# Channel-major queries and one unit order per engine in the last two layers of a four-layer kernel

## The diff under test

The query projection takes the weights as the stationary operand, so queries come out with channels on partitions and tokens along the row, in bank bS[1], which held the first key block. The bias of the queries becomes a per-partition bias of the eviction on ScalarE. GpSimd rotates them on 64 partitions with a second table of cosines and sines. A is made as a column by four matmuls with one moving column each; that column is 1/norm, which kvp no longer carries. ScalarE copies A into SBUF and writes the high part of A * Q with A as a scale, VectorE the low part; the product `yb` and its transposes are gone. Key channels are reordered to match. Each engine has its own string of units.

```diff
-PATTERN_B = "GFYFKKGYFKFKKNNKFG"
+PATTERN_B = {
+    "tensor": "GGFKYFKFYKFKKNNKGF",
+    "scalar": "GGFKYFKFYKFKKNNKGF",
+    "vector": "GFYFGFYKKKKNKNGKFF",
+    "gpsimd": "GGGYYKKKKKKNNFFFFF",
+}
...
-        def phase_b(*streams):
-            assert {c: PATTERN_B.count(c) for c in B_SLOTS} == B_SLOTS
+        def phase_b(pattern, *streams):
+            assert {c: pattern.count(c) for c in B_SLOTS} == B_SLOTS
             stream = dict(zip(B_SLOTS, streams))
             for step in range(BATCHES + 3):
                 live = {c: stream[c](step - lag) for c, lag in LAGS_B.items() if 0 <= step - lag < BATCHES}
-                for c in PATTERN_B:
+                for c in pattern:
                     if c in live:
...
                 pool.wait_ge(b_qev, b + 1)
-                rot = v2(qb, NT)[:, :, 0:P].rearrange("p t (e j) -> p t e j", e=2)
-                t1, t2 = (u[:, :].rearrange("p (t e j) -> p t e j", t=NT, e=2) for u in (qt1, qt2))
-                cb = c1r[:, 0].rearrange("p t (o j) -> p t o j", o=1).broadcast_to([P, NT, 2, 64])
-                rotate(rot, t1, t2, rot, cb, c1r[:, 1], b_qrot, b + 1).then_inc(b_qr, 1)
+                half = P // 2
+                q, t1, t2 = (pairs(u)[0:half] for u in (qb, qt1, qt2))
+                cos, sin = (cs1t[0:half, i * S:(i + 1) * S] for i in range(2))
+                ops.tensor_tensor(t1, q, cos.rearrange("p (o n) -> p o n", o=1).broadcast_to([half, KD, S]), ALU.mult)
+                ops.tensor_tensor(t2[:, 0], q[:, 1], sin, ALU.mult)
+                ops.tensor_tensor(t2[:, 1], q[:, 0], sin, ALU.mult).then_inc(b_qrot, 1)
+                pool.wait_ge(b_qrot, b + 1)
+                ops.tensor_tensor(q[:, 0], t1[:, 0], t2[:, 0], ALU.subtract)
+                ops.tensor_tensor(q[:, 1], t1[:, 1], t2[:, 1], ALU.add).then_inc(b_qr, 1)
...
                 act.wait_ge(b_q, b + 1)
-                ops.activation(qb[:, :], bC[0], ACT.Copy).then_inc(b_qev, 1)
-                for _ in range(4):
-                    yield
+                if b >= 1:
+                    act.wait_ge(b_ylo, b)
+                else:
+                    act.wait_ge(c_in["b3"], 32)
+                for c in range(KD):
+                    ins = ops.activation(qb[:, c * S:(c + 1) * S], bS[1][:, c * S:(c + 1) * S], ACT.Identity,
+                                         bias=cs1t[:, 2 * S + c:2 * S + c + 1])
+                ins.then_inc(b_qev, 1)
+                for _ in range(3):
+                    yield
+                act.wait_ge(b_A, b + 1)
+                ops.activation(a_col[:, :], bS[1][:, 0:KD], ACT.Copy).then_inc(b_a, 1)
+                yield
 
             def mix(b):
-                transposed(yT_hi[:, :])
+                act.wait_ge(b_qr, b + 1)
+                act.wait_ge(b_a, b + 1)
+                for c in range(KD):
+                    ops.activation(yT_hi[:, c * S:(c + 1) * S], qb[:, c * S:(c + 1) * S], ACT.Copy, scale=a_col[:, c:c + 1]).then_inc(b_yhi, 1)
...
-                dve.wait_ge(b_krn, b + 1)
-                for t in range(NT):
-                    kv = v2(kvs, NT)[:, t, :]
-                    ops.scalar_tensor_tensor(out=v2(kvp, NT)[:, t, :], in0=kv[:, 0:D], scalar=krn[:, t:t + 1], in1=kv[:, D:2 * D],
-                                             op0=ALU.mult, op1=ALU.mult).then_inc(b_kvp, 1)
-                yield
-                dve.wait_ge(b_A, b + 1)
-                dve.wait_ge(b_qr, b + 1)
-                ops.tensor_tensor(v2(yb, NT), v2(qb, NT), bS[1][:, 0:D].rearrange("p (o n) -> p o n", o=1).broadcast_to([P, NT, D]),
-                                  ALU.mult).then_inc(b_y, 1)
+                kv = v2(kvs, NT)
+                ops.tensor_tensor(v2(kvp, NT), kv[:, :, 0:D], kv[:, :, D:2 * D], ALU.mult).then_inc(b_kvp, 1)
+                yield
                 yield
 
             def mix(b):
                 x = xB[b]
-                transposed(yT_hi[:, :], yT_lo[:, :])
+                for c in range(KD):
+                    h = slice(c * S, (c + 1) * S)
+                    dve.wait_ge(b_yhi, at(b, KD, c + 1))
+                    ins = ops.scalar_tensor_tensor(out=yT_lo[:, h], in0=qb[:, h], scalar=a_col[:, c:c + 1], in1=yT_hi[:, h].bitcast(F32),
+                                                   op0=ALU.mult, op1=ALU.subtract)
+                ins.then_inc(b_ylo, 1)
...
+            def over_tokens(buf, k):
+                return buf[:, :].rearrange("p (t k n) -> p k t n", t=NT, k=KD)[:, k]
 
             turns = itertools.count(1)
             turn = {}
@@ -1730,31 +1758,42 @@
                     if t == 0:
                         pe.wait_ge(t_lo, turn["G", b])
                         if b >= 1:
-                            pe.wait_ge(b_y, b)
+                            pe.wait_ge(b_a, b)
                     exact_b((bS[1], bC[1])[t], cT_hi, cT_lo, t, O_WIN, 3 * D, D, 3 * D, 0).then_inc(b_kv, 1)
                     yield
-                small(b_qev, b + 1)
-                for t in range(NT):
-                    ins = exact_b(bC[0][:, t * D:(t + 1) * D], cT_hi, cT_lo, t, O_WIN, 3 * D, 0, D, 0)
+                pe.wait_ge(b_ssq, at(b, NT, 1))
+                for c in range(KD):
+                    ps = bS[1][:, c * S:(c + 1) * S]
+                    for k in range(KD):
+                        wh, wl = (wB(w, O_WIN, k, 3 * D, c * P, (c + 1) * P) for w in (wb_hi, wb_lo))
+                        xh, xl = (over_tokens(v, k) for v in (cT_hi, cT_lo))
+                        nc.tensor.matmul(ps, wh, xh, start=k == 0, stop=False)
+                        nc.tensor.matmul(ps, wh, xl, start=False, stop=False)
+                        ins = nc.tensor.matmul(ps, wl, xh, start=False, stop=k == KD - 1)
                 ins.then_inc(b_q, 1)
                 yield
                 yield
                 yield
-                pe.wait_ge(b_kvp, at(b, NT, NT))
+                pe.wait_ge(b_kvp, b + 1)
+                pe.wait_ge(b_krn, b + 1)
+                pe.wait_ge(b_qev, b + 1)
                 pe.wait_ge(b_ssq, at(b, NT, NT))
-                for t in range(NT):
-                    ins = nc.tensor.matmul(bS[1][:, 0:D], ones[:, :], v2(kvp, NT)[:, t, :], start=t == 0, stop=t == NT - 1)
+                for c in range(KD):
+                    for t in range(NT):
+                        ins = nc.tensor.matmul(bS[1][:, c:c + 1], v2(kvp, NT)[:, t, c * P:(c + 1) * P], krn[:, t:t + 1],
+                                               start=t == 0, stop=t == NT - 1)
                 ins.then_inc(b_A, 1)
                 yield
 
             def mix(b):
-                pe.wait_ge(b_y, b + 1)
-                transposed(("Y", b), yb)
-                yield
-                pe.wait_ge(t_lo, turn["Y", b])
+                yield
+                pe.wait_ge(b_ylo, b + 1)
                 small(b_x, b + 1)
                 for t in range(NT):
-                    ins = exact_b(bC[0][:, t * D:(t + 1) * D], yT_hi, yT_lo, t, O_WOUT, D, 0, D, 3 * D)
+                    ps = bC[0][:, t * D:(t + 1) * D]
+                    nc.tensor.matmul(ps, sel_r[:, :], br_r[:, 3 * D:4 * D], start=True, stop=False)
+                    ins = exact(ps, lambda k: yT_hi[:, k * S + t * P:k * S + (t + 1) * P], lambda k: yT_lo[:, k * S + t * P:k * S + (t + 1) * P],
+                                lambda k: wB(wb_hi, O_WOUT, k, D, 0, D), lambda k: wB(wb_lo, O_WOUT, k, D, 0, D), KD, first=False)
                 ins.then_inc(b_at, 1)
...
-    return np.concatenate([np.arange(0, D // 2, 2), np.arange(1, D // 2, 2), np.arange(D // 2, D)])
+    h = D // 2
+    return np.concatenate([np.arange(0, h, 2), np.arange(h, h + P // 2), np.arange(1, h, 2), np.arange(h + P // 2, D)])
```

More of the change, by code:

```diff
@@ L102, with build @@
 PREP_FROM = 3
-PATTERN_B = "GFYFKKGYFKFKKNNKFG"
+PATTERN_B = {
[4 more added lines that the diff above has]
+}
 def at(n, per, k):
     return n * per + k
-def build(nc, x, w_a, w_e, w_b, tern12, tern3, rbias, brows, rope0, rope1, eye, tri, etab, out):
+def build(nc, x, w_a, w_e, w_b, tern12, tern3, rbias, brows, rope0, rope1, rope1t, eye, tri, etab, out):
     ctx = ExitStack()
@@ L162, in build @@
         ssq, ssm, krn = sb("ssq", NT), sb("ssm", NT), sb("krn", NT)
+        a_col = sb("a_col", KD)
         asum = sb("asum", 6)
@@ L182, in build @@
             qb = sb("qb", NT * D, F32, inner)
-            kt1, kt2, qt1, qt2 = (sb(n, NT * P, F32, inner) for n in ("kt1", "kt2", "qt1", "qt2"))
+            kt1, kt2 = (sb(n, NT * P, F32, inner) for n in ("kt1", "kt2"))
+            qt1, qt2 = (sb(n, KD * S, F32, inner) for n in ("qt1", "qt2"))
             kvp = sb("kvp", NT * D, F32, inner)
             sqj = sb("sqj", NT * D, F32, inner)
-            yb = sb("yb", NT * D, F32, inner)
             hD = sb("hD", NT * D, F32, inner)
@@ L248, in build @@
             cs1 = sb("rope1_sb", 2 * NT * 64, F32, inner)
+            cs1t = sb("rope1t_sb", 2 * S + KD, F32, inner)
         ctx.enter_context(nc.sbuf_tensor("under_phases", [P, LATE], F32))
@@ L292, in build @@
```

(46 more changed lines are left out.)

## The computation

```python
x = x + _L0_attn_ref(_layernorm(x), ...)          # softmax attention
x = x + _L0_ffn_ref(_layernorm(x), ...)           # 8 experts, top 2, and a shared one
x = x + _L1_attn_ref(_layernorm(x), W_in, b_in, W_out, b_out)
x = x + _L1_ffn_ref(_layernorm(x), w1, w2, w3)

def _L1_attn_ref(X, W_in, b_in, W_out, b_out):
    QKV = jnp.einsum('bsd,ed->bse', X, W_in) + b_in
    Q, K, V = jnp.split(QKV, 3, axis=-1)
    Q = rope(Q, 128)                               # pairs of the first 128 channels
    K = rope(K, 128)
    A = jnp.sum(K / max(norm(K), 1e-12) * V, axis=-2)   # one row of 256 per batch
    Y = A[:, None, :] * Q
    return jnp.einsum('bsd,ed->bse', Y, W_out) + b_out + X

def _L1_ffn_ref(x, w1, w2, w3):                    # ternary weights
    return bitlinear(sigmoid(bitlinear(x, w1)) * bitlinear(x, w2), w3)
```

## Where the time went without the edit

| what | value |
|---|---|
| median of three runs | 660.74 us |
| profiled execution: its own time, and its span | 656.21 us, 654.4 us |
| busy over the span: TensorE, VectorE, ScalarE, GpSimd | 510.9, 416.6, 275.7, 296.2 us |
| chain that ended last | TensorE 53%, VectorE 22%, ScalarE 10%, GpSimd 5% |
| granted TensorE clock, mean | 0.936 |

### Its profile

One profiled execution on the slowest core, in us unless ns is written; L12 is line 12 of the kernel. 1 busy time (PEld: TensorE's weight loads), 2 busy tenths in 40 slices (PEclk: granted clock), 3 DMA queues, 4 the chain that ended last, 5 costly groups with the idle time before them and its releaser, 6 DMA issues.

```text
span 654.4 us, 10436 instructions
## 1 busy us (share of the span) xinstructions
PE 510.9 (78%) x3538; PEld 411.6 (63%) x3538; DVE 416.6 (64%) x1048; ACT 275.7 (42%) x587; POOL 296.2 (45%) x394
## 2 busy tenths in 40 slices
PE   3667789887888888787777879983559888898866
PEld 2534456555565656656477879872448777887765
DVE  4632647667575767667386747991576777886542
ACT  2425363644637363642533347641123233433222
POOL 4355532616455362621434536983674554422200
PEclk9666979999999999998999999998598999999988
DMA  8700000110201010100264345336211110100000
GB/s 293 315 2 17 3 32 1 50 18 1 67 1 49 1 35 17 35 18 1 55 216 131 75 117 157 98 81 203 63 33 33 49 41 10 50 16 18 17 1 32
DMA packets 32020, 40.10 MB, mean 61 GB/s; under 512 B 9856, under 2 KB 28032, under 8 KB 31072
## 3 DMA queue, kind: packets, MB, share of 16 engines
q1 hardware_dynamic: 26304, 25.83, 11.9%
q0 software_dynamic: 4432, 9.33, 5.6%
q10 hardware_dynamic: 1232, 4.26, 1.9%
HBM read 27.25 MB, written 12.03 MB: 60 GB/s over the span
## 4 chain that ended last, share of the span: by engine, by line
PE 53%; DVE 22%; ACT 10%; POOL 5%; issue 5%; DMA 4%; another core or an unknown queue 0%; SPq 0%; ACTq 0%; DVEq 0%; POOLq 0%
PE bank_p L1405 4%; PE bank_c L1506 4%; PE bank_s L1405 4%; ACT pT L865 3%; DVE nmx L1095 3%; PE bank_s L1535 3%; PE bank_c L1487 3%; PE bank_g L1409 3%; PE bank_p L1409 2%; PE bank_g L1411 2%; PE bank_g L1410 2%; PE bank_p L1411 2%; PE bank_p L1410 2%; PE bank_p L1781 2%; DMA xt<-h_rows,tb_x 2%
## 5 line engine op out<-in xcount | busy, mean ns | idle before, releaser
L865 ACT ACTIVATE pT<-bank_s 128x512 f32<-128x512 f32 x128 | 69.5, 596 | 38.9 <-PE bank_s L1535 38.2
L1095 DVE TENSOR_REDUCE nmx<-bank_c 128x2 f32<-128x512 f32 x70 | 48.0, 685 | 34.3 <-PE bank_c L1506 24.8
L565 POOL TENSOR_TENSOR rt<-raw,rope_sb 128x384 f32<-128x384 f32 x14 | 14.0, 998 | 89.8 <-ACT raw L797 82.7
L675 POOL DMA_INDIRECT xt<-h_rows,tb_x x39 | 38.7, 992 | 33.0 <-DMA tb_x<-row_ids 14.5
L1506 PE MATMUL bank_c<-kT,qT 64*128 64x256 f32 x140 | 36.1, 339 | 17.3 <-DVE nmx L1095 15.8
L1506 PEld LDWEIGHTS bank_c<-kT,qT 64*128 64x128 f32 x140 | 21.8, 194 | 37.2 <-DVE nmx L1095 29.2
L1535 PE MATMUL bank_s<-qT,kT 64*128 64x512 f32 x128 | 36.7, 517 | 9.4 <-ACT pT L865 6.5
L1095 DVE TENSOR_REDUCE nmx<-bank_s 128x2 f32<-128x512 f32 x53 | 34.3, 682 | 11.4 <-PE bank_s L1506 7.3
L728 POOL DMA_INDIRECT yg<-y_rows,row x32 | 31.4, 981 | 18.8 <-DMA y_rows<-yt 10.2
L1016 DVE TENSOR_TENSOR mh_lo<-bank_s,mh_hi 128x512 fp32r<-128x512 f32 (+1 forms) x42 | 27.2, 647 | 17.0 <-ACT mh_hi L785 16.9
L1487 PE MATMUL bank_c<-pT,vv 128*32 128x256 f32 x512 | 35.5, 397 | 1.4 <-ACT pT L865 1.2
(11 more groups left out here) (300 smaller groups left out, 1782.4 us busy)
## 6 DMA issues: line engine op xcount, KB each, us to landing
y_rows<-yt SPq DMA_DIRECT2D x39, 128.0 KB, 2.2
we_raw<-in_w_e SPq DMA_DIRECT2D x4, 1216.0 KB, 13.8
xL<-in_x SPq DMA_DIRECT2D x8, 256.0 KB, 2.9
xW<-in_x SPq DMA_DIRECT2D x8, 256.0 KB, 2.8
h_rows<-hB SPq DMA_DIRECT2D x8, 256.0 KB
x_mid<-xW SPq DMA_DIRECT2D x8, 256.0 KB, 2.3
xB<-x_mid SPq DMA_DIRECT2D x8, 256.0 KB, 4.3
out_y<-xB SPq DMA_DIRECT2D x8, 256.0 KB, 2.3
```

Source lines behind the costliest of these rows:

```text
L675: ops.indirect_dma_start(xt[i % 4][:, :], None, h_d[:, :], bass.IndirectOffsetOnAxis(ap=tb_x[:, i:i + 1], axis=0)).then_inc(m_in[i % 4], 16)
L865: ops.activation(probs(a, h, tc), bS[h], ACT.Exp).then_inc(a_exp, 1)
L1095: ops.tensor_reduce(dst, first_bank(b, u).rearrange("p (st n) -> p st n", st=NT), AX.X, ALU.max, negate=True).then_inc(a_max, 1)
```

## A guess before measuring

TensorE and VectorE, neither full, wait for each other in fixed order; steps fall from 20.68 to about 19.1 us. Six to seven full steps give about 10 us, the drain 2 us more: 648 us, range 638 to 658.

## Timing with the edit

Run time went up by 2.1%.

The kernel became slower: 672.89 us median of four runs (671.39 to 676.78) against 661.86 us (655.87 to 666.05), a ratio of 1.0206 with a 95% interval of 1.0117 to 1.0296. Ratios leave out slow runs, here the one of 666.05 us before, and medians take them in. The forecast was 648 us, range 638 to 658.

What follows compares the result with a forecast made beforehand.

Steps and rivals of the forecast that it cites:

- the key-value product at about half of 1.17 us: VectorE, each pipeline step: the product, 1.17 us in two pieces, becomes one piece and saves about half.
- What the change takes off a step: Last two layers' pipeline: dropped transposes, product and other work save about 1.2 us on TensorE, 1.1 us on VectorE.
- a step of about 19.1 us: Pipeline of the last two layers: a full-clock step falls from 20.68 us by 1.6 us.
- A third saved of the matmuls that make the row A: TensorE: A's 1.03 us becomes short matmuls that still load weights; a third counted as saved.
- The 1.2 us wait before the last matmul: TensorE, feed-forward: idles until the third low part is written; output projection and queries, moved behind the third up-projection, should cover it.
- the 0.8 us wait of TensorE for the normalised input: TensorE idles 0.8 us before transposing the normalised input; normalising before the key-value product should cut this.
- The strongest way to a loss that was named: GpSimd's longer rotation slows VectorE and delays the third hidden block: step grows 1 us, near 668 us; over 2% slower 0.04.
- New orders for TensorE and VectorE: Pipeline steps: reordered work should cover TensorE's 1.2 us wait and cut its 0.8 us wait.

## Review

### Why the prediction was wrong

**The main cause.** The change was slower because in the changed kernel GpSimd issues its four gathers, some 4.8 us of its queue, ahead of the reciprocal root that the last layer's normalisation needs. With the gathers put back to the end of GpSimd's step, and nothing else altered, the changed kernel took 653.7 us instead of 672.9 us. The kernel before with only GpSimd's order altered took 678.2 us instead of about 661 us. So this one string costs 17 to 19 us in either layout, and without it the change is a gain of 1.0% (interval 0.5% to 1.5%).

**The second cause.** The forecast counted the key-value product at about half of 1.17 us. It took 1.69 us, because GpSimd's rotation of the queries, started at the same moment, holds it up: in the run with the gathers put back the product took 1.75 us, began 0.13 us after a multiplication of 1.34 us on GpSimd and ended 0.54 us behind it. When the rotation was held back until the product was written, the product took 0.69 us. In the changed kernel that is worth 6.6 us (672.9 to 666.3 us), with the gathers last as well 6.6 us (653.7 to 647.1 us). Both figures carry several microseconds of noise: set against the kernel before as timed beside each run they are 4.7 and 5.3 us. Within that noise the two causes add up, to 24 to 26 us together.

This hold-up was not new. In the kernel before, the second of two equal VectorE operations beside the old rotation already took 0.83 us instead of 0.29 (VectorE, then GpSimd):

```profile
551.40 0.29 DVE L1351 TENSOR_TENSOR kvs<-kt 128x128 f32<-128x128 f32 x1
551.61 0.83 DVE L1352 TENSOR_TENSOR kvs<-kt 128x128 f32<-128x128 f32 x1
...
551.48 0.81 POOL L565 TENSOR_TENSOR qt<-qb,rope_sb 128x256 f32<-128x256 f32 x1
```

The wait for the rotation was never tried in the kernel before, so how much of the 1.8% that the kernel with both causes removed gains (647.1 us, ratio 0.9817) belongs to the new layout, and how much to that wait, is not shown.

The Trainium skill's page "SBUF — State Buffer", section "SBUF: two separate sides", says that VectorE and GpSimd share one pair of SBUF ports as an exclusive lock: a VectorE instruction with two SBUF inputs, or in a two-port mode, and a GpSimd instruction that reads SBUF block each other, and whichever starts first keeps the pair to its end. The trace agrees for operations with two SBUF inputs: one grew from 0.29 to 1.38 us beside the rotation, the product from 0.69 to 1.75 us, and both went back when the rotation was moved. The normalisation, which has one large SBUF input, grew from 0.73 to 1.60 us as well; whether it runs in such a mode no run shows.

**Point by point.**

- *What the change takes off a step (transposes, the product A * Q, half of the key-value product, bias matmuls): TensorE 1.2 us, VectorE 1.1 us, and a step of about 19.1 us.* Borne out in part. With both causes removed a step is 19.7 us at full clock, 1.0 us less than before and not 1.6. TensorE is busy 17.44 us of it, only 0.5 us less, and VectorE 14.48 us, 1.55 us less, some of which is the hold-up that ended; VectorE's two terms as named make 1.27 us, not 1.1. The kernel took 647.1 us then, and the forecast was 648 us: that agreement is luck, of a kernel that was not the one forecast and with a longer step than forecast.
- *A third saved of the matmuls that make the row A.* No. They took 1.03 us as four records of the trace with 256 columns each and take 1.05 us at full clock as eight records of one column, up to 1.87 us at half clock.
- *The 1.2 us wait before the last matmul is covered.* Right where the clock was low: 0.3 us remained with the gathers last. With the rotation moved too it is about 1.3 us a step again, now for the residual sum that frees the bank.
- *Normalising ahead of the key-value product cuts the 0.8 us wait of TensorE for the normalised input.* This is the step that failed. In the last three steps with gathers of the changed kernel TensorE waited 1.6, 1.6 and 2.8 us for that input (hD), as long as hD itself waited for GpSimd's root; in the step ahead of them it waited 5.4 us, where the kernel before waited 3.7 us. With the gathers put back to the end the waits are 2.6 us in that step and at most 0.3 us in the later ones. The forecast followed the new strings on TensorE and VectorE and gave GpSimd's string no cost at all; GpSimd looked free, being busy 10.63 of 20.68 us. Its string moves a unit of almost 5 us in front of one of 0.7 us that others wait for.
- *The strongest way to a loss that was named: the rotation on GpSimd slows VectorE, 668 us.* The rotation does cost, and its size was near (about 5 to 7 us), but with the new orders it alone does not make the kernel slower: with the gathers put back it took 653.7 us. The risk that did come true, GpSimd's queue, was not among those named, and a loss beyond 2% had a chance of 4%.
- *New orders for TensorE and VectorE.* They matter less than it seemed. With the rotation out of the way the channel-major layout in the old common order took 649.9 us, with the new orders (gathers last) 647.1 us; the intervals overlap. What the new orders did buy is tolerance of the rotation: with it in the way the old order took 674.9 us and the new orders with the gathers last 653.7 us. In the old order's trace three VectorE operations, and not one, are held up before the transposes.

**The clock.** In the kernel with the gathers last, TensorE waited 1.01 us for the product, and some 2 us behind that wait the matmuls of the first up-projection began 0.21 us apart instead of 0.12 us: 1.2 GHz and not 2.4 GHz, 0.92 on average over the step. With the rotation moved the step shows 1.00. The Trainium skill's page "TensorE: Matmul & The Clock Gate", section "What's actually happening", names these two levels and ties the lower one to idleness. Here the fall did follow a wait, but the wait alone does not decide it: the changed kernel's step without gathers (586.06 to 606.20 us) has the same wait, 1.01 us, before the same matmuls and kept 1.00. What else the fall needs stays open. The step that kept the clock took 20.14 us against 20.35 us, so of the 0.6 us that a step gained when the rotation was moved the clock is about 0.2 us; that is an estimate from these two steps, which differ in other things too.

### What to carry to other kernels

When engines get orders of their own, follow each engine's string for what it makes other engines wait: an engine that is half idle still delays the end if a long unit stands ahead of a short one that someone needs. Price such gathers as queue time of the engine that issues them: four took 4.8 us here. And when work moves to GpSimd or grows there, look which VectorE operations run in the same microseconds, and shift one of the two if the VectorE operation is on the path. Here one added wait for the finished product brought about 5 to 7 us, and two waits in the old common order brought 25 us.

### What was not expected of the hardware

- Four indirect gathers hold GpSimd's queue for 4.8 us, though each lands about 2.7 us after its issue: about 0.95 us each and 0.30 us between them.
- A GpSimd multiplication of 64 partitions by 512 elements takes 1.26 us undisturbed, an addition of 128 by 512 takes 1.30 us, and a multiplication of 64 by 256 takes 0.72 us. In these rows half the partitions save almost nothing, and half the row length saves nearly half. The rotation with channels on partitions has rows twice as long and went from about 3.0 us in the kernel before to 4.2 us with the rotation moved out of VectorE's way.
- A VectorE operation of 0.29 us can take 1.38 us beside a GpSimd operation, while the low parts read from PSUM, beside the same rotation, kept their 0.68 us.
